# Edge flags read from PSUM instead of SBUF by the scans of a two-layer graph kernel

## Chip, cores and metric

One core of a Trainium2 chip runs the whole program. The metric is the device time of one execution in microseconds; the time of the kernel before is the median of three runs.

## What is computed

The reference applies four layers to `x` (2500 nodes, 256 features), with 80,000 edges sorted by destination: a graph attention layer with 4 heads, a mixture of experts, a graph attention layer with 8 heads and self loops, and a second mixture with a closing layer norm. The change touches the two attention layers. Cut to what matters, each does this per edge and head:

```python
scores = leaky_relu(e_s[src] + e_d[dst])
m  = segment_max(scores, dst)          # the largest score of each destination
ex = exp(scores - m[dst])
denom = segment_sum(ex, dst)
agg = segment_sum(ex[..., None] * h[src], dst) / denom
```

## The kernel before

Each layer handles its edges in three phases, written one after another in `edge_layer`. Nothing but semaphores orders them, so an engine enters the next phase as soon as its own part is through.

**Scores** (`edge_scores`). TensorE looks up the source score of every edge, VectorE picks it out. Meanwhile GpSimd gathers feature rows ahead of need: one indirect DMA fetches 128 rows of the table in DRAM (L934), eight of them fill a *quad* (1024 edges), and SyncE stores each quad back to DRAM in the order in which it will be read. The last rounds of these gathers are issued only after the score lookup's last result was picked: 32 gathers in the first layer, 64 in the second. They therefore start when the next phase starts.

**Weights** (`edge_weights`). Edges lie as 125 chunks, one to a partition, 640 edges along the free dimension. The largest score of each destination's run of edges comes from scans: `best[i] = max(best[i-1] + flag[i], score[i])`, where the flag is 0 inside a run and hugely negative where a run begins (`begin_flag`) or, going backwards, ends (`end_flag`). The flags are bfloat16 in SBUF, computed once. There is a group of `H` scans (4, then 8 heads) for each of five uses: forward over the scores, forward over the destination scores, forward again with the carries of the previous chunk, backward, and backward with carries. Two of the groups start from a constant, three from a per-partition scalar (`dst_start`, `carry_col`). Between them `carries()` turns the chunk borders over in TensorE, runs one small scan over 128 chunks (L1111, its flag operand `ps_pass` already read from PSUM) and turns the result back. Then come additions, the leaky relu, an exponential on ScalarE and transposes back. In this phase GpSimd issues the held gathers and after them those of the ring (L892), for the first quads of the next phase.

**Messages** (`pass_messages`). Steps of 512 edges: VectorE builds a selection matrix (L1333) and multiplies the gathered rows in a ring of 8 quads by the weights (L1347), TensorE multiplies the two (L1366, eight matmul instructions a step) and counts `summed` up, VectorE adds the result to the node sums (L1342). The step at which a slot of the ring is free again is read from a table, and GpSimd waits on it before it gathers into the slot:

```python
sums = (lambda quad: pool.wait_ge(between.summed, steps_through(nc, s, ENG.Pool, quad - g.order.free))) if q >= g.order.free else None
```

`order.free` is 3 in the first layer and 5 in the second: quads 0 to 2 (0 to 4) need no sum; quad 3 (5) waits until the two steps of quad 0 have been summed. From turn 1 on every second slot of the ring is filled from the staged rows by SyncE instead of by gathers; the last turns are all gathers again.

PSUM has eight banks. In the weights phase before the change, four hold the transposes and one each holds borders, passes and carries.

Of the kernel before, what the change touches and what calls it, by code (L numbers as in the profile page):

```python
# [36 lines left out]
ACT = mybir.ActivationFunctionType  # L37
# [3 lines left out]
P = 128  # L41
# [6 lines left out]
TB = 512  # L48
# [4 lines left out]
CL = CT * P  # L53
# [28 lines left out]
BIG = 1.0e30  # L82
# [513 lines left out]
def edge_scores(nc, s, block, between, stage, tag, edge, parts, node, node_dram, line, dst_line, dst_start, H, placed):  # L596
# [6 lines left out]
    with ExitStack() as ctx:  # L603
# [53 lines left out]
        @block.scalar  # L657
        def _(act):
            def load(two, b, first):
                if not first:  # L660
                    act.wait_ge(pair_in, two * 16)
                act.dma_start(pair[0:2, b, :, :].rearrange("p i e -> p (i e)"),
                              s.src_pair[:, bass.ds(two * (2 * ITEM * P), 2 * ITEM * P)]).then_inc(pair_in, 16)

            def keep(it, q, first):
                for half in range(2):
                    act.wait_ge(spread, it * 2 + (half + 1))
                    if half == 0 and not first:
                        act.wait_ge(hot_ready, it - (lanes - 1))
                    act.activation(rows[0:KEYS, q, half * HALF:(half + 1) * HALF], ps_b[(2 * q + half) % 4][0:KEYS, :],  # L670
                                   ACT.Copy).then_inc(rows_kept, 1)

            act.wait_ge(pair_zero, 1)
            load(0, 0, True)
            load(1, 1, False)
            for q in range(lanes):
                keep(q, q, True)
                if q % 2:
                    load(PAIRS + q // 2, q // 2, False)
            with act.Fori(1, NITEM // lanes - 1) as turn:  # L680
                for q in range(lanes):
                    keep(turn * lanes + q, q, False)
                    if q % 2:
                        load(turn * 2 + (PAIRS + q // 2), q // 2, False)
            for q in range(lanes):
                keep(NITEM - lanes + q, q, False)
            act.wait_ge(scattered, 16 * (NT + 1))
            act.dma_start(dst_line[:, :, :].rearrange("p l h -> p (l h)"), line[0:EP, :].rearrange("(c l) h -> c (l h)", l=CL)).then_inc(line_in, 16)

# [299 lines left out]
def edge_weights(nc, s, block, between, g, stage, picks, tag, edge, dst_line, dst_start, acc, best_weight, H, self_loops):  # L989
# [9 lines left out]
    with ExitStack() as ctx:  # L999
# [9 lines left out]
        border, carry_col = m.sb("border", [P, 2, H]), m.sb("carry_col", [P, 2, H])  # L1009
        carry_row = m.sb("carry_row", [H, 2, P + 1])  # L1010
        ps_t = [m.ps(f"ps_t{i}", [P, 4 * P]) for i in range(4)]
        ps_border, ps_pass, ps_carry = m.ps("ps_border", [P, 512]), m.ps("ps_pass", [P, 512]), m.ps("ps_carry", [P, 512])
        chain, turned, copied, scanned = (m.sem(n) for n in ("chain", "turned", "copied", "scanned"))
        border_ready, border_turned, carry_ready, carry_turned = (m.sem(n) for n in ("border_ready", "border_turned", "carry_ready", "carry_turned"))
        shifted, exp_ready, back_turned, back_copied = *(m.sem(n) for n in ("shifted", "exp_ready", "back_turned")), between.back_copied
# [9 lines left out]
        @block.gpsimd  # L1025
        def _(pool):
            for q in range(RQ):
                if q == RQ - STAGES:
                    stage.all_stored(pool)
                sums = (lambda quad: pool.wait_ge(between.summed, steps_through(nc, s, ENG.Pool, quad - g.order.free))) if q >= g.order.free else None  # L1030
                gather_quad(pool, s, g, 0, q, QUAD, sums)
# [31 lines left out]

        @block.scalar
        def _(act):
            for i in range(banks):
                act.wait_ge(turned, i + 1)
                act.activation(src_line.rearrange("p h l -> p (h l)")[:, i * 4 * P:(i + 1) * 4 * P], ps_t[i % 4][:, :], ACT.Copy).then_inc(copied, 1)
            def exponentials(part):
                line = src_line[:, part * GH:(part + 1) * GH, :]  # L1070
                act.wait_ge(shifted, part + 1)
                act.activation(line, line, ACT.Exp).then_inc(exp_ready, 1)

            exponentials(0)
            for i in range(CT * len(backs)):
                if i == CT * (len(backs) - 2) and groups == 2:
                    exponentials(1)
                act.wait_ge(back_turned, i + 1)
                (_, _, out, part), u = backs[i // CT], i % CT
                out = out[:, :, part * GH:(part + 1) * GH].rearrange("p (c t) x -> p t x c", t=CT)[:, u, :, :]  # L1080
                act.activation(out, ps_t[i % 4][:, :].rearrange("p (x c) -> p x c", c=P), ACT.Copy).then_inc(back_copied, 1)

        @block.vector
        def _(dve):
            link = Chain(dve, chain)
            link(dve.memset(carry_row[:, :, :], -BIG))

            for way, flag in enumerate((s.begin_flag, s.end_flag)):
                link(dve.tensor_reduce(pass_col[:, way:way + 1], flag[:, :], AX.X, ALU.min))
                link(dve.tensor_copy(pass_cols[:, way, :], pass_col[:, way:way + 1].broadcast_to([P, H])))  # L1090
            flip = slice(None, None, -1)
            heads_done = [0]

            def add_each(heads, head_op):

                for h in heads:
                    if heads_done[0] >= GH:
                        dve.wait_ge(by_head, heads_done[0] - GH + 1)
                    head_op(h).then_inc(by_head, 1)
                    heads_done[0] += 1  # L1100

            def scan(out, flag, line, first):
                dve.tensor_tensor_scan(out, flag, line, first, ALU.add, ALU.max).then_inc(scanned, 1)

            def carries(way):

                dve.wait_ge(border_turned, way + 1)
                order = slice(None) if way == 0 else flip
                run = carry_row[:, way, 1 - way:1 - way + P]
                link(dve.tensor_copy(run, ps_border[0:H, 0:P]))  # L1110
                link(dve.tensor_tensor_scan(run[:, order], ps_pass[0:H, 0:P][:, order], run[:, order], -BIG, ALU.add, ALU.max))  # L1111
                dve.sem_inc(carry_ready, 1)
                dve.wait_ge(carry_turned, way + 1)
                link(dve.tensor_copy(carry_col[:, way, :], ps_carry[:, 0:H]))


            for h in range(H):
                dve.wait_ge(copied, (h * CT + CT - 1) // 4 + 1)
                scan(best[:, h, :], s.begin_flag[:, :], src_line[:, h, :], -BIG)
            dve.wait_ge(scanned, H)  # L1120
            link(dve.tensor_copy(border[:, 0, :], best[:, :, CL - 1]))
            dve.sem_inc(border_ready, 1)
            dve.wait_ge(between.scattered, 16 * (NT + 1))
            dve.wait_ge(between.line_in, 16)
            for h in range(H):
                scan(dst[:, h, :], s.begin_flag[:, :], dst[:, h, :], dst_start[:, h:h + 1])
            carries(0)
            for h in range(H):
                scan(best[:, h, :], s.begin_flag[:, :], src_line[:, h, :], carry_col[:, 0, h:h + 1])
            dve.wait_ge(scanned, 3 * H)  # L1130
            dve.wait_ge(copied, banks)

            for h in range(H):
                scan(full[:, h, flip], s.end_flag[:, flip], best[:, h, flip], -BIG)
            dve.wait_ge(scanned, 4 * H)
            link(dve.tensor_copy(border[:, 1, :], full[:, :, 0]))
            dve.sem_inc(border_ready, 1)
            add_each(range(H), lambda h: dve.tensor_tensor(src_line[:, h, :], src_line[:, h, :], dst[:, h, :], ALU.add))
            carries(1)
            for h in range(H):  # L1140
                scan(full[:, h, flip], s.end_flag[:, flip], best[:, h, flip], carry_col[:, 1, h:h + 1])
            dve.wait_ge(scanned, 5 * H)

            for part in range(groups):
                heads = range(part * GH, (part + 1) * GH)
                add_each(heads, lambda h: dve.tensor_tensor(full[:, h, :], full[:, h, :], dst[:, h, :], ALU.add))
                if self_loops:
                    add_each(heads, lambda h: dve.scalar_tensor_tensor(out=full[:, h, :], in0=dst[:, h, :], scalar=2.0, in1=full[:, h, :], op0=ALU.mult, op1=ALU.max))
                for line in (full, src_line):
                    add_each(heads, lambda h: dve.scalar_tensor_tensor(out=line[:, h, :], in0=line[:, h, :], scalar=NEG, in1=line[:, h, :], op0=ALU.mult, op1=ALU.max))  # L1150
                add_each(heads, lambda h: dve.tensor_tensor(src_line[:, h, :], src_line[:, h, :], full[:, h, :], ALU.subtract))
                dve.wait_ge(by_head, heads_done[0])
                dve.sem_inc(shifted, 1)
# [1839 lines left out]
```

## Time and profile before

| | us |
|---|---|
| median of 3 runs (2309.78 to 2315.35) | 2314.72 |
| span of the profiled execution, the only time that is recorded for it | 2738.8 |
| first layer: weights phase on VectorE | 319.7 to 373.2 |
| first layer: message steps | 390.4 to 1066 |
| second layer: weights phase on VectorE | 1756.1 to 1866.9 |
| second layer: message steps | 1892.6 to 2436 |

A row of the profile names the engine, the source line and the tiles (out<-in). POOL is GpSimd, DVE VectorE, ACT ScalarE, PE TensorE, SP SyncE. A wait stands as the idle time in front of an instruction, with what ended it.

### The profile page before, as it was taken

What the parts mean: (1) busy time and instruction counts of PE and PEld (TensorE: products, weight loads), DVE (VectorE), ACT (ScalarE), POOL (GpSimd) and SP (SyncE); (2) the same over time, 40 slices, a digit from 0 to 9 for tenths busy, and PEclk for the clock granted to TensorE, in tenths of its full rate; (3) what the DMA queues carried; (4) which work ended last, traced back from release to release, by engine and by line L of the source; (5) the groups of instructions that cost most, each with busy time, mean ns of one, the idle gap of its engine ahead of it and who ended that gap; (6) DMA issues with size and microseconds to landing.
All of it is one profiled execution on the core that took longest, in us unless ns stands there. A gap on an engine that the chain in (4) does not pass through costs nothing. (4 is left out here: it accounts for less than half of the span.)

```text
span 2738.8 us, 38544 instructions
## 1 busy us (share of the span) xinstructions
PE 1679.5 (61%) x9983; PEld 1342.2 (49%) x9983; DVE 1652.3 (60%) x2687; ACT 833.9 (30%) x2134; POOL 1444.6 (53%) x1557
## 2 busy tenths in 40 slices
PE   4367534677655544486655777504477767767688
PEld 4255423455543433486544566403355545545577
DVE  6455763677654545676424655796366657668675
ACT  3144210000000000465212222205355545534454
POOL 3655676655656664526155555477665655530050
PEclk8599857788876776588777999856689888878899
DMA  4535544555423333344152545454555555331010
GB/s 137 183 101 159 178 140 123 170 174 157 120 81 92 95 92 106 112 142 131 51 175 81 163 154 160 161 190 128 157 166 170 172 164 158 106 101 32 4 43 31
DMA packets 132988, 346.47 MB, mean 127 GB/s; under 512 B 39881, under 2 KB 66521, under 8 KB 119347
## 3 DMA queue, kind: packets, MB, share of 16 engines
q0 software_dynamic: 66144, 180.94, 23.5%
q1 hardware_dynamic: 63407, 158.51, 16.5%
q10 hardware_dynamic: 3364, 6.16, 0.7%
q8 instruction: 31, 0.51, 0.1%
q14 instruction: 42, 0.34, 0.0%
HBM read 262.24 MB, written 83.28 MB: 126 GB/s over the span
## 5 line engine op out<-in xcount | busy, mean ns | idle before, releaser
L1366 PE MATMUL ms_ps_m<-ms_msg,ms_pick 128*128 128x260 f32 x1408 | 415.6, 458 | 287.1 <-issue 199.8
L892 POOL DMA_INDIRECT e_ring<-table,e_index x465 | 442.6, 952 | 252.2 <-issue 137.6
L1347 DVE TENSOR_TENSOR ms_msg<-e_ring,ms_ps_w 128x1040 f32<-128x1040 f32 (+1 forms) x352 | 436.6, 1240 | 141.8 <-issue 128.0
L1366 PEld LDWEIGHTS ms_ps_m<-ms_msg,ms_pick 128*128 128x128 f32 x1408 | 313.0, 229 | 389.7 <-issue 332.2
L1366 PE MATMUL ms_ps_m<-ms_msg,all_xn 128*128 128x272 f32 x1408 | 386.0, 437 | 191.5 <-issue 167.1
L892 POOL DMA_INDIRECT e_ring<-table,l_index x369 | 353.9, 959 | 227.3 <-issue 111.1
L1366 PEld LDWEIGHTS ms_ps_m<-ms_msg,all_xn 128*128 128x128 f32 x1408 | 290.0, 212 | 287.3 <-issue 218.9
L767 PE MATMUL sc_ps_e<-sc_keys,sc_hot 125*128 125x100 bf16 (+1 forms) x3840 | 322.7, 241 | 168.6 <-DVE all_xn L712 141.7
L767 PEld LDWEIGHTS sc_ps_e<-sc_keys,sc_hot 125*128 125x128 bf16 x3840 | 276.8, 104 | 238.8 <-issue 123.4
L934 POOL DMA_INDIRECT w_staged<-table,l_stage_index x256 | 257.3, 1005 | 183.5 <-issue 66.9
L670 ACT ACTIVATE sc_rows<-sc_ps_b 125x512 bf16<-125x512 f32 x320 | 171.2, 598 | 433.6 <-PE sc_ps_b L755 251.8
L712 DVE TENSOR_REDUCE all_xn<-sc_ps_e 128x800 f32 (+1 forms) x240 | 234.7, 984 | 108.8 <-remote 64.2
L1292 ACT ACTIVATE ms_ps_w<-all_xn 128x16 f32 x176 | 33.0, 187 | 660.0 <-DVE ms_msg L1347 386.8
L1342 DVE TENSOR_TENSOR all_acc<-all_acc,ms_ps_m 128x260 f32 (+1 forms) x352 | 149.9, 426 | 134.0 <-issue 68.1
L1333 DVE SCALAR_TENSOR_TENSOR ms_pick<-graph_dst_col,graph_tile_base,ms_ps_lane 128x512 f32<-128x512 f32 x176 | 130.8, 743 | 134.8 <-issue 129.5
L934 POOL DMA_INDIRECT e_ring<-table,e_stage_index x160 | 159.3, 996 | 94.7 <-PE sc_ps_e L767 49.0
L707 DVE TENSOR_SCALAR sc_hot<-sc_rows,all_node_of 125x1024 bf16<-125x1024 bf16 x160 | 80.5, 504 | 140.2 <-PE sc_ps_e L767 88.9
L1333 DVE SCALAR_TENSOR_TENSOR all_xn<-graph_dst_col,graph_tile_base,ms_ps_lane 128x256 f32<-128x256 f32 x176 | 83.8, 476 | 117.5 <-issue 116.5
L755 PE MATMUL sc_ps_b<-sc_pair,sc_which 128*128 (+1 forms) x320 | 109.0, 422 | 47.9 <-DMA sc_pair<-src_pair 24.5
L1297 ACT ACTIVATE ms_gap<-graph_lane_row,ms_offset 128x128 f32<-128x128 f32 x352 | 120.4, 389 | 14.8 <-issue 11.2
L2688 POOL TENSOR_TENSOR all_xn<-all_xn,last_b 128x256 f32<-128x256 f32 x20 | 19.4, 1009 | 186.1 <-DVEq L2630 186.1
L1305 ACT ACTIVATE all_xn<-ms_gap,ms_one 128x256 f32<-128x256 f32 x176 | 89.1, 506 | 12.1 <-DMA dst_scores<-all_score 7.7
(513 smaller groups left out, 2743.3 us busy)
## 6 DMA issues: line engine op xcount, KB each, us to landing
ahead<-w_staged SPq DMA_DIRECT2D x32, 1056.0 KB
e_ring<-ahead SPq DMA_DIRECT2D x32, 1056.0 KB
ahead<-e_ring SPq DMA_DIRECT2D x20, 1040.0 KB
e_ring<-ahead SPq DMA_DIRECT2D x20, 1040.0 KB
e_ring<-table,e_index POOLq DMA_INDIRECT x465
all_acc<-ahead SPq DMA_DIRECT2D x27, 256.0 KB
ahead<-all_acc SPq DMA_DIRECT2D x27, 256.0 KB
e_ring<-table,l_index POOLq DMA_INDIRECT x369
```

Source lines behind the costliest of these rows:

```text
L670: act.activation(rows[0:KEYS, q, half * HALF:(half + 1) * HALF], ps_b[(2 * q + half) % 4][0:KEYS, :], ACT.Copy).then_inc(rows_kept, 1)
L712: dve.tensor_reduce(edge[:, bass.ds(it * ITEM + sub * SL, SL), :], found, AX.X, ALU.max).then_inc(picked, 1)
L755: pe.matmul(ps_b[(2 * i + half) % 4][:, :], which[:, :], b[:, i, half * HALF:(half + 1) * HALF], start=True, stop=True).then_inc(spread, 1)
L767: mm = pe.matmul(ps_e[lane][:, t * SLOT:t * SLOT + C], hot[0:KEYS, q % HOTS, cols], keys[0:KEYS, part, :, :].rearrange("p g h -> p (g h)") ...
L892: pool.indirect_dma_start(out=g.ring[:, slot * QUAD + i // GT, i % GT, :], out_offset=None, in_=s.table[:, :], in_offset=bass.IndirectOffs ...
L934: pool.indirect_dma_start(out=stage.rows[:, b, t, :], out_offset=None, in_=s.table[:, :], in_offset=bass.IndirectOffsetOnAxis(ap=stage.ind ...
L1297: wide = act.activation(gap[:, t - OURS, :], s.lane_row[:, :], ACT.Abs, bias=offset[:, t:t + 1])
L1305: act.activation(pick[:, b, OURS:GT, :], gap[:, :, :], ACT.Relu, scale=-1.0, bias=one[:, 0:1]).then_inc(late_pick_ready, 1)
L1333: dve.scalar_tensor_tensor(out=pick[:, b, 0:OURS, :], in0=s.dst_col[:, bass.ds(group * GT, GT)][:, 0:OURS].unsqueeze(2).broadcast_to([P, O ...
L1342: dve.tensor_tensor(into, into, ps_m[(q - LATE) % DEPTH][:, 0:W], ALU.add).then_inc(added, 1)
L1347: dve.tensor_tensor(msg[:, b, :, 0:R].rearrange("p t (h o) -> p t h o", h=H), ring[:, bass.ds(slot, 1), :, :].rearrange("p a t (h o) -> p ...
L1366: mm = pe.matmul(ps_m[b][:, 0:W], pick[:, b, t, :], msg[:, b, t, :], start=t == 0, stop=t == GT - 1)
```

## The change

ScalarE copies both flag arrays into PSUM as float32 at the start of its weights phase, and all five groups of scans take their flag operand from there. Borders, passes and carries now share one bank, which frees two; the flags take three (`TB` is 512, so `ps_flags` is 128 x 1536 float32; `CL` is 640). These three banks held the spread ids of the score phase, so ScalarE first waits until it has itself copied all of those out (`rows_kept`); the wait stands in front of a DMA that it also issues. The two reductions over the flags (L1089) still read them in SBUF.

```diff
             for q in range(lanes):
                 keep(NITEM - lanes + q, q, False)
+            act.wait_ge(rows_kept, NITEM * 2)
             act.wait_ge(scattered, 16 * (NT + 1))
             act.dma_start(dst_line[:, :, :].rearrange("p l h -> p (l h)"), line[0:EP, :].rearrange("(c l) h -> c (l h)", l=CL)).then_inc(line_in, 16)
...
-        ps_border, ps_pass, ps_carry = m.ps("ps_border", [P, 512]), m.ps("ps_pass", [P, 512]), m.ps("ps_carry", [P, 512])
+        ps_small = m.ps("ps_small", [P, 512])
+        ps_border, ps_pass, ps_carry = ps_small[:, 0:P], ps_small[:, P:2 * P], ps_small[:, 2 * P:2 * P + H]
+        ps_flags = m.ps("ps_flags", [P, 3 * TB])
+        begin_flag, end_flag = ps_flags[:, 0:CL], ps_flags[:, CL:2 * CL]
+        flags_kept = m.sem("flags_kept")
...
         def _(act):
+            act.activation(begin_flag, s.begin_flag[:, :], ACT.Copy).then_inc(flags_kept, 1)
+            act.activation(end_flag, s.end_flag[:, :], ACT.Copy).then_inc(flags_kept, 1)
             for i in range(banks):
...
+            dve.wait_ge(flags_kept, 2)
             for h in range(H):
                 dve.wait_ge(copied, (h * CT + CT - 1) // 4 + 1)
-                scan(best[:, h, :], s.begin_flag[:, :], src_line[:, h, :], -BIG)
+                scan(best[:, h, :], begin_flag, src_line[:, h, :], -BIG)
...
             for h in range(H):
-                scan(dst[:, h, :], s.begin_flag[:, :], dst[:, h, :], dst_start[:, h:h + 1])
+                scan(dst[:, h, :], begin_flag, dst[:, h, :], dst_start[:, h:h + 1])
...
             for h in range(H):
-                scan(full[:, h, flip], s.end_flag[:, flip], best[:, h, flip], -BIG)
+                scan(full[:, h, flip], end_flag[:, flip], best[:, h, flip], -BIG)
```

The two groups with carries are edited alike.

## Rows read from the trace of the kernel before

**Rows 1.** The page: each engine's busy time, share of the span and instructions.

```profile
PE 1679.5 (61%) x9983; PEld 1342.2 (49%) x9983; DVE 1652.3 (60%) x2687; ACT 833.9 (30%) x2134; POOL 1444.6 (53%) x1557
```

**Rows 2.** Message phases in two windows: busy time and count of each engine.

```profile
390.00:460.00 70.00, 39.96 (x112) 29.52 (x112) 30.48 (x40) 2.62 (x14) 46.08 (x50) 0.70 0.35 92
1905.00:1975.00 70.00, 32.55 (x104) 24.03 (x104) 24.81 (x38) 24.07 (x85) 45.57 (x50) 0.70 0.44 130
```

**Rows 3.** Timeline of GpSimd, second layer: start, us, what, idle before.

```profile
1763.81 1.08 POOL L934 DMA_INDIRECT w_staged<-table,l_stage_index  x1 [0.31 <-issue]
...
1774.15 1.14 POOL L934 DMA_INDIRECT w_staged<-table,l_stage_index  x1 [0.30 <-issue]
...
1912.23 0.94 POOL L892 DMA_INDIRECT e_ring<-table,l_index  x1 [0.30 <-issue]
...
1919.43 0.22 POOL L861 COPY l_index<-graph_src_col 128x32 int32<-128x32 int32 x1
```

**Rows 4.** Windows of the scans, staging gathers alone: us, POOL busy (count).

```profile
322.08:346.84 24.76, 19.34 (x17) 0.58 0.53 172
353.42:359.30 5.88, 4.66 (x5) 0.50 0.45 140
1758.49:1805.88 47.39, 37.15 (x33) 0.55 0.52 160
1817.51:1829.19 11.68, 9.24 (x9) 0.50 0.56 176
```

**Rows 5.** The source line of the scans, L1103: ns min/median/max, first and last start.

```profile
L1103 DVE TENSOR_TENSOR_SCAN e_dst_line<-graph_begin_flag,e_dst_start,e_dst_line x12: 1527/1528/1553, 328.1 to 1780.2; 128x640 f32<-128x640 bf16 x12
...
L1103 DVE TENSOR_TENSOR_SCAN all_xn<-graph_end_flag,e_weight x8: 1466/1468/1492, 1794.7 to 1804.4; 128x640 f32<-128x640 bf16 x8
```

**Rows 6.** VectorE groups of the second weights phase: busy, mean ns.

```profile
L1150 DVE SCALAR_TENSOR_TENSOR all_xn<-all_xn 128x640 f32<-128x640 f32 x8 | 6.1, 815 | 0.0
...
L1111 DVE TENSOR_TENSOR_SCAN wt_carry_row<-wt_ps_pass,wt_carry_row 8x128 f32<-8x128 f32 x2 | 0.8, 411 | 0.1
```

**Rows 7.** The page's groups whose operand lies in PSUM.

```profile
L1347 DVE TENSOR_TENSOR ms_msg<-e_ring,ms_ps_w 128x1040 f32<-128x1040 f32 (+1 forms) x352 | 436.6, 1240 | 141.8 <-issue 128.0
...
L712 DVE TENSOR_REDUCE all_xn<-sc_ps_e 128x800 f32 (+1 forms) x240 | 234.7, 984 | 108.8 <-remote 64.2
...
L1342 DVE TENSOR_TENSOR all_acc<-all_acc,ms_ps_m 128x260 f32 (+1 forms) x352 | 149.9, 426 | 134.0 <-issue 68.1
```

**Rows 8.** Timeline of ScalarE where the first and second weights phases begin.

```profile
307.27 1.09 ACT L670 ACTIVATE sc_rows<-sc_ps_b 125x512 bf16<-125x512 f32 x2
320.67 3.16 ACT L1068 ACTIVATE all_acc<-wt_ps_t 128x512 f32<-128x512 f32 x5 [12.31 <-PE wt_ps_t L1041]
...
1742.48 0.59 ACT L670 ACTIVATE sc_rows<-sc_ps_b 125x512 bf16<-125x512 f32 x1
1756.88 4.12 ACT L1068 ACTIVATE all_acc<-wt_ps_t 128x512 f32<-128x512 f32 x8 [13.81 <-PE wt_ps_t L1041]
```

**Rows 9.** The source line of the DMA behind the new wait, L688.

```profile
L688 ACTq DMA_DIRECT2D e_dst_line<-line x2: 366/368/369, 307.0 to 1742.2; - x2
...
DMA to landing us min/median/max: 9.2/9.2/9.2
```

**Rows 10.** First layer, timelines of GpSimd (end of quad 2, quad 3) and TensorE.

```profile
398.28 0.95 POOL L892 DMA_INDIRECT e_ring<-table,e_index  x1 [0.30 <-issue]
403.26 0.95 POOL L892 DMA_INDIRECT e_ring<-table,e_index  x1 [4.03 <-PE ms_ps_m L1366]
...
391.80 8.36 PE L1366 MATMUL ms_ps_m<-ms_msg,ms_pick 128*128 128x260 f32 x24 [11.49 <-DVE ms_msg L1347]
```

**Rows 11.** Second layer: GpSimd (end of quad 4, quad 5) and TensorE.

```profile
1903.94 0.94 POOL L892 DMA_INDIRECT e_ring<-table,l_index  x1 [0.30 <-issue]
1909.72 0.94 POOL L892 DMA_INDIRECT e_ring<-table,l_index  x1 [4.84 <-remote]
...
1893.95 6.63 PE L1366 MATMUL ms_ps_m<-ms_msg,all_xn 128*128 128x272 f32 x16 [17.87 <-ACT all_xn L1305]
```

More of the change, by code:

```diff
@@ L1125, in _ @@
             for h in range(H):
-                scan(dst[:, h, :], s.begin_flag[:, :], dst[:, h, :], dst_start[:, h:h + 1])
+                scan(dst[:, h, :], begin_flag, dst[:, h, :], dst_start[:, h:h + 1])
             carries(0)
             for h in range(H):
-                scan(best[:, h, :], s.begin_flag[:, :], src_line[:, h, :], carry_col[:, 0, h:h + 1])
+                scan(best[:, h, :], begin_flag, src_line[:, h, :], carry_col[:, 0, h:h + 1])
             dve.wait_ge(scanned, 3 * H)
@@ L1140, in _ @@
             for h in range(H):
-                scan(full[:, h, flip], s.end_flag[:, flip], best[:, h, flip], carry_col[:, 1, h:h + 1])
+                scan(full[:, h, flip], end_flag[:, flip], best[:, h, flip], carry_col[:, 1, h:h + 1])
             dve.wait_ge(scanned, 5 * H)
```

## The prediction, made before the changed kernel was run

> **What bounds the kernel now.** I read the page first, then windows over the two message phases, then the timelines of the weights phases engine by engine. The page shows no engine above 61% [rows 1], so no busy share answers the question; the stage has to be read by its waits. In the message phase the reader is to see that GpSimd is the steady engine: in a window of 70 us it starts 50 instructions in either layer, while VectorE is busy 30.5 and 24.8 us and TensorE 40.0 and 32.6 [rows 2]. A gather alone takes 0.94 us with 0.30 us in front of it, a period of 1.25 us [rows 3], and a quad of eight takes 10 us. So just after the weights phase the layer goes at the pace of the gathers. An earlier gather stream would make the whole layer earlier, provided that nothing else holds the stream.
>
> In the weights phase two chains run side by side. VectorE goes through scans and additions, and its end starts the message phase. GpSimd issues held gathers, then ring gathers, with no wait but its own. The chains meet again at quad 3 of the first layer and quad 5 of the second, where GpSimd waits for the sum of quad 0.
>
> **What the change moves on GpSimd.** Beside the scans a gather takes 1.08 us or 1.14 us instead of 0.94 [rows 3], with the same 0.30 in front. The first value belongs to scans that start from a constant, the second to those that start from a scalar, and 1.38 and 1.44 us are close to the scans' own 1.47 and 1.53 us less their overlap: one gather per scan. In the message phase, where each VectorE instruction takes an operand from PSUM (L1333, L1342, L1347), the gather is at 0.94. The reading is that a gather is held until the running scan ends, and that an operand in PSUM lifts that. The Trainium skill says the same in "SBUF — State Buffer", section "Who interferes with whom": a VectorE instruction with two SBUF inputs contends with a GpSimd instruction that reads SBUF, and one with at most one SBUF input does not. By that rule the slowdown goes away completely here.
>
> How much the stream gains: the four windows hold 17+5 and 33+9 entries, of which each window cuts two, so 20 and 40 whole gathers in 30.6 and 59.1 us [rows 4]. At 1.25 us, plus an index copy of 0.22 us and its gap [rows 3], they would take 25.4 and 50.4 us. GpSimd therefore gains **5.2 us in the first layer and 8.7 us in the second**. The additions and relus after the scans keep two SBUF inputs and keep their slowdown.
>
> **What it moves on VectorE.** The scan takes 1468 ns from a constant, 1528 ns from a scalar [rows 5]. To compare it with the small scan L1111, which has its flags in PSUM as float32 and takes 411 ns for 128 elements [rows 6], I need the rate: L1347 and L1342 take 1240 ns for 1040 elements and 426 ns for 260 [rows 7], 1.044 ns an element, and a scan at twice that, 2.09. What is left is 132 ns for the large scan in SBUF and 144 ns for the small one in PSUM. One rate fits both, and the fixed part differs by 12 ns. Other rows agree: L1150, all in SBUF, 815 ns for 640 elements, 147 ns fixed [rows 6]; L1347, 155 ns. Reading across a bank border costs nothing visible: L712 reads 800 elements over two banks in 984 ns, 149 ns fixed [rows 7].
>
> The bounds: below, zero. A scan faster than before I exclude, since small and large scan have one rate with either type and place. Above, if the small scan hides something, I keep 60 ns, the difference between the two kinds of scan and the only surcharge of an operand that the rows show: 20 and 40 scans make 3.6 us. Between them the 8 and 12 ns are the nearest rows: **0.5 us** in all.
>
> A rule that speaks against the change stands in the Trainium skill, "VectorE: DVE Perf Modes", section "The TRN2 errata — SBUF-src ops pay a fixed extra latency per instruction". It puts the fixed part at 58 cycles for SBUF and 120 for PSUM; by it a scan would be 65 ns longer and the 60 scans 3.9 us. The trace differs: it has 8 to 12 ns [rows 5 to 7].
>
> **What it adds on ScalarE.** Two copies of 640 elements, each near the 0.6 us of a 512-element copy, so 1.5 us in all. ScalarE sits idle 12.3 us and 13.8 us before its first transposed bank [rows 8]; the copies lie there, and the first scan comes later still. Without that cover they would cost 1.5 us a layer. The new wait on `rows_kept` puts the DMA of `dst_line` behind the last two copies, from 307.0 to 308.4 us and from 1742.2 to 1743.1 us [rows 8, 9]. It lands 9.2 us after its issue [rows 9], so by 318 and 1753 us. Its readers, the second group of scans, begin at 328.1 us and, seven periods before 1780.2, at 1770 us [rows 5]. Nothing is late. Behind the waiting DMA on ScalarE stand only the flag copies. Sharing one bank among border, pass and carry adds no wait: TensorE writes each only after VectorE has read the one before.
>
> **The sum.** What counts is how far quad 3 and quad 5 can start earlier.
>
> In the profiled execution GpSimd is already early: it ends quad 2 at 399.2 and waits 4.0 us; it ends quad 4 at 1904.9 and waits 4.8 us [rows 10, 11]. What it waits for depends on the start of the message phase, which is VectorE's and does not move. Here the 5.2 and 8.7 us only make the waits longer: 9.2 and 13.5 us. The gain is zero, and the cost 0.5 us.
>
> The median is 424 us below this span, so the unprofiled runs have less delay somewhere, and the waits may be shorter there. TensorE ends the 24 matmuls of three steps at 400.2, two steps at two thirds of that, 397.4 to 398.5, and yet GpSimd goes on only at 403.3. In the second layer 16 matmuls, two steps, end at 1900.6 and GpSimd goes on at 1909.7 [rows 10, 11]. If the release came with the end of the second step plus 0.3 us, quad 3 would now start at 399.5 and then at 398.6, a gain of 0.9; quad 5 now at 1905.2, then at 1900.9, a gain of 4.3. Together 5.2 us. I take the middle of 0 and 5.2, less 0.5: **2.1 us**, 2314.7 - 2.1 = **2312.6 us**, its own range 2309 to 2316. In the profile the same sum gives a span of 2739, no more than 5 below.
>
> **Rivals.**
> - *The stream is not held at all.* If in unprofiled runs the sum of quad 0 comes 8 us before GpSimd needs it, the whole 5.2 + 8.7 us pass through: 2314.7 - 13.9 + 0.5 = 2301 us. For it: GpSimd sets the pace afterwards [rows 2]. Against it: quads 3 and 5 would start at 394.3 and 1896.5, 2.5 us after TensorE's first matmul, and one step alone takes 2.8 and 3.3 us [rows 10, 11].
> - *PSUM reads cost a fixed surcharge.* Scans lengthen by 60 ns and the gathers gain nothing at the gate, because the gate moves with VectorE: 3.6 us slower, 2318.3 us. It decides when the surcharge exceeds some 40 ns a scan. Against it stand the 12 ns.
> - *The large scan runs slower per element from PSUM.* A third cycle for each of 640 elements (1.04 ns) is 0.67 us a scan, 60 scans 40 us: 2355 us. Against it: the small scan's rate, and L712.
> - *The hold on the gathers is not lifted*, because it comes from the scalar or the output: no change, 2314.7 us. Against it: L1333 takes a scalar, all three instructions of a message step but for the PSUM operand are like the scans, and the gathers beside them are at 0.94 [rows 3].
>
> **Chances.** Forecast 0.58, stream free (wholly or by more than half) 0.18, fixed surcharge 0.09, slower rate or another loss of that size 0.07, hold not lifted 0.08. A measurement tells 0.3%, 6.9 us, from no change. Faster by more: 0.18 and 0.02 of the forecast, 0.20. Slower by more: 0.07 and 0.03 of the surcharge, 0.10. The rest, 0.70, within. The range 2302 to 2319 takes in most of the free stream and the surcharge.
>
> **What would show it.** Right: the scans at 1468 and 1528 ns within 15; gathers beside the scans at 0.94 with none at 1.08 or 1.14; the first ring gather 5 and 8 to 9 us earlier against the start of the scans; an idle time of about 9 and 13 us before quads 3 and 5; the first message multiplication no earlier. Wrong: the first multiplication moves, a scan's duration moves by over 20 ns, or quads 3 and 5 start earlier by more than 5 us.

## The result and the profile after

| | before | after |
|---|---|---|
| first comparison, median us | 2314.6 | 2299.4 |
| second (`c1_after`) | 2318.7 | 2308.5 |
| third (`c2_after`) | 2314.8 | 2301.1 |

The ratios are 0.994 [0.9921, 0.9959], 0.9962 [0.9936, 0.9989] and 0.9935 [0.9913, 0.9957]. The change makes the kernel 9 to 15 us faster. The forecast had 2.1 us, and the first comparison's 2299.4 us lies below its range; the rival in which GpSimd's stream is not held by the sums had 13.4 us.

The profile after has a span of 2294.8 us. The profile of before on which the forecast rests has 2738.8 us, 424 us above the median, and it turned out to be a poor witness of how the engines stand to one another. A second profile of the unchanged kernel (`e0_before`, below) has 2309.1 us, and it is that one with which the changed kernel is compared.

First the waits of GpSimd in the first layer's message phase. The columns are the total wait, how often, and the longest. Before, in the stretched execution:

```profile
POOL e_ring L892 <- issue: 137.6, 435, 2.4
POOL e_ring L892 <- PE ms_ps_m L1366: 70.8, 18, 9.3
```

After:

```profile
POOL e_ring L893 <- issue: 136.9, 451, 2.4
POOL e_ring L893 <- PE ms_ps_m L1374: 3.2, 11, 0.3
```

The 137 us of "issue" are the 0.30 us in front of each gather. The 70.8 us of waiting for sums is what [rows 10] showed a piece of, and it is not there after the change: the longest wait is 0.3 us, no more than the gap that stands there anyway. GpSimd never waits at the gate, here or in the second layer. The unchanged kernel's second profile, below, shows that this is not the change's doing. It is the other side that waits. VectorE at the start of the first layer's message phase, after:

```profile
289.89 4.59 DVE L1327 MEMSET all_acc<- 128x5440 f32 x1 [10.40 <-ACT ms_ps_lane L1316]
296.01 0.75 DVE L1341 SCALAR_TENSOR_TENSOR ms_pick<-graph_dst_col,graph_tile_base,ms_ps_lane 128x512 f32<-128x512 f32 x1 [1.53 <-issue]
311.86 1.24 DVE L1355 TENSOR_TENSOR ms_msg<-e_ring,ms_ps_w 128x1040 f32<-128x1040 f32 x1 [15.10 <-SPq L1280]
```

and at the start of the second:

```profile
1539.18 0.47 DVE L1341 SCALAR_TENSOR_TENSOR all_xn<-graph_dst_col,graph_tile_base,ms_ps_lane 128x256 f32<-128x256 f32 x1
1547.70 1.25 DVE L1355 TENSOR_TENSOR ms_msg<-e_ring,ms_ps_w 128x1056 f32<-128x1056 f32 x1 [8.06 <-SPq L1280]
```

VectorE is ready for the first multiplication and stands for 15.1 and 8.1 us, until the first quad of rows is in the ring (L1280 is SyncE's step that passes the rows on). In the forecast's profile it could begin at once in the first layer, at 390.4. On the page this wait stands in the group of L1355, as the idle time behind the bar: 338 us of waiting for rows, where the same group in the stretched profile had 141.8 us idle and 128.0 of them "issue" [rows 7]:

```profile
L1355 DVE TENSOR_TENSOR ms_msg<-e_ring,ms_ps_w 128x1040 f32<-128x1040 f32 (+1 forms) x352 | 436.1, 1239 | 341.6 <-SPq L1280 338.1
L893 POOL DMA_INDIRECT e_ring<-table,e_index x465 | 440.2, 947 | 141.5 <-issue 137.2
```

What the change does to the gathers is seen in a window of 65 us over the second layer's scans (count, busy, mean ns, idle before them). The unchanged kernel, second profile:

```profile
L934 POOL DMA_INDIRECT w_staged<-table,l_stage_index x46 | 51.2, 1113 | 13.8 <-issue 13.4 <-DMA w_staged<-table,l_stage_index 0.3
```

The changed kernel, same window (1412 to 1477 us):

```profile
L935 POOL DMA_INDIRECT w_staged<-table,l_stage_index x53 | 50.5, 954 | 16.0 <-issue 15.7 <-DMA w_staged<-table,l_stage_index 0.3
```

The counts include gathers that the window cuts, so the size is better taken from the means. Above 0.95 us each, 46 gathers of 1113 ns lose 7.5 us and 53 of 954 ns lose 0.2: 7.3 us less in this window, and 8.1 us less over the whole stretch from the first scan to the last. The forecast had 8.7 from [rows 4]. In the first layer's window (226 to 266 us) 28 gathers of 1147 ns become 31 of 978, in `c2_after` 32 of 1006: 4.6 and 3.7 us less, where the forecast had 5.2.

In the first layer a part of this is given back at once. From the last scan to the ring's first gather, unchanged kernel (262.5 to 301 us) and changed (265.7 to 300 us):

```profile
L934 POOL DMA_INDIRECT e_ring<-table,e_stage_index x29 | 29.0, 1001 | 8.7 <-issue 8.7
```

```profile
L935 POOL DMA_INDIRECT e_ring<-table,e_stage_index x24 | 26.0, 1085 | 7.2 <-issue 7.2
```

The earlier stream meets the additions and relus at another point and loses 3.2 us there instead of 1.5. Other profiles show the same, 1000 or 1001 ns wherever the first layer's scans read SBUF, 1085 to 1088 ns in the reruns of the change and in `e2_first_layer_only`. So some 2.5 us are left in the first layer and 8 in the second.

The scans themselves, after (min/median/max ns):

```profile
L1110 DVE TENSOR_TENSOR_SCAN e_dst_line<-wt_ps_flags,e_dst_start,e_dst_line x12: 1526/1527/1551, 234.4 to 1428.5; 128x640 f32<-128x640 f32 x12
L1110 DVE TENSOR_TENSOR_SCAN all_xn<-wt_ps_flags,e_weight x8: 1460/1463/1491, 1442.9 to 1452.6; 128x640 f32<-128x640 f32 x8
```

1527 and 1463 ns against 1528 and 1468 [rows 5]: the operand in PSUM costs these scans nothing. And ScalarE, with its two copies and the idle time behind them:

```profile
218.88 0.71 ACT L1071 ACTIVATE wt_ps_flags<-graph_begin_flag 128x640 f32<-128x640 bf16 x1 [0.45 <-ACT sc_rows L670]
219.53 0.69 ACT L1072 ACTIVATE wt_ps_flags<-graph_end_flag 128x640 f32<-128x640 bf16 x1
226.65 0.60 ACT L1075 ACTIVATE all_acc<-wt_ps_t 128x512 f32<-128x512 f32 x1 [6.43 <-PE wt_ps_t L1046]
```

They end 6.4 us before ScalarE has anything else to do.

### The profile page after: what moved, and what is told of

Its sections match the earlier page's. It is cut to its first block and busy times, and to the rows that moved or that the text cites. A ratio compares the mean times of both kernels' runs of the same rounds, so it can differ in the third digit from the quotient of the medians.

```text
span 2294.8 us, 38473 instructions
## 1 busy us (share of the span) xinstructions
PE 1597.4 (70%) x9905; PEld 1294.3 (56%) x9983; DVE 1644.1 (72%) x2687; ACT 834.9 (36%) x2138; POOL 1451.8 (63%) x1557
## 5 line engine op out<-in xcount | busy, mean ns | idle before, releaser
L1355 DVE TENSOR_TENSOR ms_msg<-e_ring,ms_ps_w 128x1040 f32<-128x1040 f32 (+1 forms) x352 | 436.1, 1239 | 341.6 <-SPq L1280 338.1
L1374 PE MATMUL ms_ps_m<-ms_msg,ms_pick 128*128 128x260 f32 x1408 | 408.5, 448 | 196.5 <-DVE ms_msg L1355 113.1
L1374 PEld LDWEIGHTS ms_ps_m<-ms_msg,ms_pick 128*128 128x128 f32 x1408 | 303.9, 224 | 301.1 <-issue 247.2
L1374 PE MATMUL ms_ps_m<-ms_msg,all_xn 128*128 128x272 f32 x1408 | 378.9, 432 | 106.1 <-issue 80.8
L1374 PEld LDWEIGHTS ms_ps_m<-ms_msg,all_xn 128*128 128x128 f32 x1408 | 283.1, 208 | 201.7 <-issue 142.8
L935 POOL DMA_INDIRECT w_staged<-table,l_stage_index x256 | 266.3, 1040 | 86.6 <-issue 65.3
L768 PE MATMUL sc_ps_e<-sc_keys,sc_hot 125*128 125x100 bf16 (+1 forms) x3840 | 291.9, 230 | 21.3 <-DVE all_xn L713 18.4
L768 PEld LDWEIGHTS sc_ps_e<-sc_keys,sc_hot 125*128 125x128 bf16 x3840 | 256.2, 98 | 68.9 <-DVE all_xn L713 24.6
L935 POOL DMA_INDIRECT e_ring<-table,e_stage_index x160 | 160.9, 1006 | 48.6 <-issue 44.2
L2696 POOL TENSOR_TENSOR all_xn<-all_xn,last_b 128x256 f32<-128x256 f32 x20 | 19.4, 1006 | 175.1 <-DVEq L2638 175.1
L756 PE MATMUL sc_ps_b<-sc_pair,sc_which 128*128 (+1 forms) x242 | 82.5, 401 | 46.0 <-DMA sc_pair<-src_pair 29.5
```

The source lines that it names most:

```text
L768: mm = pe.matmul(ps_e[lane][:, t * SLOT:t * SLOT + C], hot[0:KEYS, q % HOTS, cols], keys[0:KEYS, part, :, :].rearrange("p g h -> p (g h)") ...
L935: pool.indirect_dma_start(out=stage.rows[:, b, t, :], out_offset=None, in_=s.table[:, :], in_offset=bass.IndirectOffsetOnAxis(ap=stage.ind ...
L1355: dve.tensor_tensor(msg[:, b, :, 0:R].rearrange("p t (h o) -> p t h o", h=H), ring[:, bass.ds(slot, 1), :, :].rearrange("p a t (h o) -> p ...
L1374: mm = pe.matmul(ps_m[b][:, 0:W], pick[:, b, t, :], msg[:, b, t, :], start=t == 0, stop=t == GT - 1)
```

## The experiments

Two theories stood at the start. **A, the stream:** the start of the ring's gathers sets the layer's end, GpSimd never waits for sums, and the time gained is the hold that is taken off the gathers. **B, the gate:** the sum of quad 0 still holds the stream, and the gain comes from elsewhere (another start of the message phase, or other behaviour of VectorE or ScalarE).

**The kernel before, once more.** No edit.

> The kernel before once more, for a second profile. The trace that the prediction read has a span of 2738.8 us where the timed runs take 2314.6; the changed kernel's has 2294.8 and 2299.4. If that first trace was stretched by something of its own, a new one has a span within 10 us of 2312, no idle time of 4 us before quads 3 and 5, and VectorE waiting some 20 us for the rows of quad 0 in the first layer (15.1 us of the changed kernel plus 5.2) and some 17 in the second (8.1 plus 8.7). If the gate that the prediction saw is real, the idle times of 4.0 and 4.8 us before quads 3 and 5 are there again.

2310.9 us, span 2309.1: this profile is not stretched. GpSimd's waits for sums from the first ring gather of the first layer to its last, 301 to 885 us:

```profile
POOL e_ring L892 <- PE ms_ps_m L1366: 3.0, 10, 0.3
```

In the second layer they are 1.8 us in six, again none above 0.3. VectorE's first multiplications of the two layers:

```profile
313.04 1.24 DVE L1347 TENSOR_TENSOR ms_msg<-e_ring,ms_ps_w 128x1040 f32<-128x1040 f32 x1 [19.43 <-SPq L1272]
...
1563.44 1.25 DVE L1347 TENSOR_TENSOR ms_msg<-e_ring,ms_ps_w 128x1056 f32<-128x1056 f32 x1 [24.25 <-SPq L1272]
```

The unchanged kernel too waits for rows, 19.4 and 24.3 us (20 and 17 were expected; the 7 us too many are taken up below); after the change it is 15.1 and 8.1. The first scan and the first ring gather of the second layer, here and after the change:

```profile
1406.25 1.49 DVE L1103 TENSOR_TENSOR_SCAN e_weight<-graph_begin_flag,all_acc 128x640 f32<-128x640 bf16 x1
...
1549.88 0.98 POOL L892 DMA_INDIRECT e_ring<-table,l_index  x1 [0.79 <-POOL l_index L861]
```

```profile
1406.76 1.49 DVE L1110 TENSOR_TENSOR_SCAN e_weight<-wt_ps_flags,all_acc 128x640 f32<-128x640 f32 x1
...
1534.95 1.48 POOL L893 DMA_INDIRECT e_ring<-table,l_index  x1 [0.79 <-POOL l_index L862]
```

That is 143.6 us before and 128.2 after; in the first layer it is 76.0 and 71.7. From the first to the last ring gather it is the same in both, 584.1 and 584.2 us in the first layer, 466.3 and 467.2 in the second, and the eleven profiles other than the stretched one all lie within 584.1 to 584.4 and 466.3 to 467.4. From the second layer's last ring gather to the program's end it is 292 to 294 us in each of them. So whatever comes off ahead of the ring's first gather comes off the end. That is what theory A says.

**Float32 flags that stay in SBUF.** ScalarE's copies, the shared bank and the waits remain; only the place of the flags is undone.

```diff
-        ps_flags = m.ps("ps_flags", [P, 3 * TB])
+        ps_flags = m.sb("ps_flags", [P, 2 * CL])
```

> The changed kernel with its float32 copies of the flags in SBUF instead of PSUM; the rest of the change stays. Theory (two SBUF operands of a scan hold the gathers): the gathers beside the scans are back at 1.08 and 1.14 us and the time is that of before, 2312 to 2317 us. Rival (the float32 type, or the rearranged banks and waits, bring the gain): 2297 to 2302 us.

Ratio 1.0006 [0.999, 1.0023]: the whole gain is gone. In the first layer's window the gathers are as before the change:

```profile
L935 POOL DMA_INDIRECT e_ring<-table,e_stage_index x28 | 32.1, 1146 | 8.4 <-issue 8.1 <-DMA e_ring<-table,e_stage_index 0.3
```

What helps is the place in PSUM, not the type, the copies or the bank. Its profiled execution, at 2300.6 us, is the fastest of its 13 (median 2314.2), so its profile is used for durations only. It had none of the long holds described in the last section, and 88 gathers between the second layer's first scan and the ring where `e0_before` has 97.

**The first layer alone, the second alone.**

```diff
+        begin_used, end_used = (begin_flag, end_flag) if H == 4 else (s.begin_flag[:, :], s.end_flag[:, :])
...
-                scan(best[:, h, :], begin_flag, src_line[:, h, :], -BIG)
+                scan(best[:, h, :], begin_used, src_line[:, h, :], -BIG)
```

and the other four groups alike; with `H == 8` for the second.

> Only the first layer's scans read the flags from PSUM, the second layer's read SBUF. Theory (each us of the gather stream is a us of the kernel): 5.2 of 13.9 us, so 5.2 to 5.7 us below before, about 2309 us. Prediction's gate: under 1 us gained here. Rival (one thing outside the scans brings the gain): 15 us gained here as well.

> Only the second layer's scans read the flags from PSUM. Theory: 8.7 of 13.9 us, so 8.7 to 9.5 us below before, about 2305.5 us, and with the first-layer variant the two gains add up to that of the whole change (15.2). Prediction's gate: about 4 us gained. Rival (outside the scans): 15 us.

Ratios 0.9973 [0.996, 0.9986] and 0.9944 [0.9927, 0.9961], that is 6.2 us (3.2 to 9.3) and 13.0 us (9.0 to 17.0). Both layers give something and the second more, in the order that the traces have (some 2.5 and 8 us). The two ratios add up to 19.2 us, more than the whole change gave and more than the 15.2 expected; the plain medians, 2310.2 and 2302.4 beside 2313.2, give 3.1 and 10.9. Both intervals begin a little above what the gathers account for in the traces, and the runs do not show where the rest comes from. Under theory B the first layer would have given 0.9 us at most.

**The change again.**

> The changed kernel again, as the reference for the three kernels that stand beside it: 2296 to 2302 us, 0.993 to 0.995 of before.

> The changed kernel a second time, to size the change. If what counts is only the hold that the scans no longer put on the gathers, the traces so far give 6.9 less 4.4 us in the first layer and 20.7 less 13.8 us in the second, 9.4 us in all, a ratio of 0.996. If it is what the windows of the forecast gave, 13.9 us, the ratio is 0.994.

0.9962 and 0.9935, 8.8 and 15.0 us by the ratios; the first missed the 0.993 to 0.995 that was expected of it. This doesn't tell 9.4 from 13.9; the three comparisons together give about 13. What the traces account for is nearer the lower figure, some 2.5 and 8 us.

**Every scan of the first group twice.** VectorE gets 5.5 us more work in the first layer and 11.1 in the second, all of it with the flags in PSUM.

```diff
             dve.wait_ge(scanned, H)
+            for h in range(H):
+                scan(best[:, h, :], begin_flag, src_line[:, h, :], -BIG)
+            dve.wait_ge(scanned, 2 * H)
```

The later waits on `scanned` count `H` more.

> The changed kernel with its first group of scans done twice: 4 and 8 scans more at a period of 1.38 us, 5.5 and 11.1 us more on VectorE, their flags in PSUM, so no gather is held. Theory (VectorE waits for the rows of quad 0, 15.1 us in the first layer and 8.1 in the second): the first layer hides it all, the second 8.1 of 11.1, so 3 us slower than the changed kernel, 2302 us. Rival (VectorE's chain sets the start of the message phase and with it the time): 16.6 us slower, 2316 us.

Ratio 0.9942 [0.9916, 0.9967], as fast as the change without it (0.9962 beside it); 3 us more had been expected. VectorE's wait for the first rows takes the extra work up:

```profile
310.54 1.24 DVE L1358 TENSOR_TENSOR ms_msg<-e_ring,ms_ps_w 128x1040 f32<-128x1040 f32 x1 [7.36 <-SPq L1283]
```

7.4 us instead of 15.1. In the second layer the first multiplication now starts without waiting for rows, and the next wait for them is down to 4.7 us from 6.7: the 3 us that the expectation left uncovered go into the waits that follow. The start of the message phase on VectorE is not what sets the time. If VectorE or the gate were the bound, this kernel would be up to 16.6 us slower.

**Time put on GpSimd alone**, in front of the ring's gathers: 20 small memsets in the first layer, 34 in the second.

```diff
+            for i in range(20 if H == 4 else 34):
+                pool.memset(between.idle[:, :], 0.0).then_inc(filler, 1)
+                pool.wait_ge(filler, i + 1)
             for q in range(RQ):
```

`between.idle` is a new tile of 128 x 128, `filler` a new semaphore.

> The changed kernel with 20 and 34 memsets of 128 x 128 on GpSimd ahead of the ring's first gathers, each some 0.26 us with its gap: 5.2 and 8.8 us of GpSimd time put back where the change took it away. Theory: the time of before comes back, 14 us slower than the changed kernel, 2313 us. Prediction's gate or a chain on VectorE: 0 to 2 us slower.

Ratio 1.0007 [0.9981, 1.0032]: the gain is gone. The median is 9.6 us above that of the changed kernel beside it, for 14.0 us put in (14 were expected); the two intervals allow for anything from 2 to 19 us. On GpSimd (start, us):

```profile
299.05 5.20 POOL L1034 MEMSET e_idle<- 128x128 f32 x20
304.42 0.21 POOL L862 COPY e_index<-graph_src_col 128x32 int32<-128x32 int32 x1 [0.17 <-POOL e_idle L1034]
305.42 0.99 POOL L893 DMA_INDIRECT e_ring<-table,e_index  x1 [0.79 <-POOL e_index L862]
```

The first ring gather is 5.3 us later than after the change, for 20 memsets that take 5.2 us. With the slack at the gate that the forecast saw, they would have cost 0 to 2 us. Together the two experiments bear out theory A: time on VectorE costs nothing here, and time on GpSimd brings back the time of before. That it costs all of itself is within the noise, not shown to the us.

**The leaky relu by way of PSUM.** The relus after the scans (L1158) still take two operands from SBUF. Here ScalarE writes 0.2 x, in pieces of 512 elements, into the three banks of the flags, which are dead by then, and VectorE takes the larger of x in SBUF and that.

```diff
-                for line in (full, src_line):
-                    add_each(heads, lambda h: dve.scalar_tensor_tensor(out=line[:, h, :], in0=line[:, h, :], scalar=NEG, in1=line[:, h, :], op0=ALU.mult, op1=ALU.max))
...
+                for i in range(2 * PIECES):
+                    j = part * 2 * PIECES + i
+                    dve.wait_ge(copied, banks + j + 1)
+                    part_of = piece((full, src_line)[i // PIECES], part, i % PIECES)
+                    dve.tensor_tensor(part_of, part_of, slots[j % 3], ALU.max).then_inc(scanned, 1)
```

> The changed kernel with the leaky relu (two SBUF operands, both the line itself) split: ScalarE writes 0.2 x into the three banks of the flags, no longer needed by then, and VectorE takes the maximum of SBUF and PSUM. Theory: the gathers beside it fall from 1.17 to 0.95, some 4 in the first layer and 8 in the second, and the one of 8.57 us in the second layer has no cause left: 2 to 12 us faster than the changed kernel, 2288 to 2298 us, since VectorE's longer chain is within its wait. Rival (VectorE's chain sets the time): each piece now waits for ScalarE, 3 to 8 us slower.

> The version in which ScalarE writes the scaled scores of the leaky relu to PSUM, a second time and beside the changed kernel. Theory: GpSimd's stream sets the time, so the 6 to 8 us of hold that this takes out of the second layer come off the changed kernel's time, a ratio of 0.992 to 0.993 to the kernel before and 0.3 to 0.4% under the changed kernel. Rival: the first time was luck of the holds, and it equals the changed kernel.

Ratios 0.9903 [0.9876, 0.9931] and 0.989 [0.9869, 0.9911]; beside it, on the same chip, the changed kernel had 0.9962 [0.9936, 0.9989] and 0.9935 [0.9913, 0.9957]. In both comparisons the intervals lie apart, the second time barely. By the medians it is 13.4 and 10.3 us faster than the changed kernel, more than the 6 to 8 us expected the second time. In the traces the gathers between the second layer's last scan and the ring lose 4.0 and 3.8 us above 0.95 each, where those of the changed kernel lose 12.4 to 13.1, of which 7.6 are one long hold (last section); in the first layer they lose 2.0 instead of 3.2 to 3.5. This version beats both kernels, with medians of 2295.1 and 2290.8 us, though VectorE loses time to ScalarE in it:

```profile
1507.20 5.03 DVE L1169 SCALAR_TENSOR_TENSOR all_xn<-e_dst_line,all_xn 128x640 f32<-128x640 f32 x4
1516.50 3.08 DVE L1175 TENSOR_TENSOR all_xn<-all_xn,wt_ps_flags 128x512 f32<-128x512 f32 x5 [4.26 <-ACT wt_ps_flags L1086]
```

VectorE stands 4.3 us for the first pieces, which costs nothing, and from 1513.3 to 1524.5 us the gathers beside these pieces all take 0.94 to 0.96 us.

## Why the prediction was wrong

**What failed is the gate.** The step reads: "What counts is how far quad 3 and quad 5 can start earlier", with a gain of 0 from the profiled execution and 5.2 us from a guess at the undisturbed one. Both ends took it that GpSimd waits for the sum of quad 0. In the eleven profiles whose spans agree with the timed executions it does not; the longest wait for a sum is 0.3 us in each. After the change TensorE's first matmuls are these:

```profile
313.24 6.26 PE L1374 MATMUL ms_ps_m<-ms_msg,ms_pick 128*128 128x260 f32 x16 [26.68 <-DVE ms_msg L1355]
```

These sixteen are the two steps of quad 0, and they end at 319.5. Quad 3 comes after 24 gathers, 30 us behind the ring's first at 300.1, so at about 330: the sum is there 10 us early. In the second layer quad 5 comes 50 us behind 1535.0, the sum of quad 0 some 20 us behind it. So nothing holds the stream's gain back from the end. The step held back 11.3 of the 13.9 us, and the forecast missed the first comparison's 15.2 us by 13.1; the gate is by far the largest part of that.

The argument against the right rival was that quads 3 and 5 "would start at 394.3 and 1896.5, 2.5 us after TensorE's first matmul". But the place of that matmul is not given by itself: it follows VectorE's first multiplication, which waits for the rows, and that starts 11.8 or 11.9 us behind the ring's first gather in every profile of a first layer but the one that was read. The price of this rival was right but for a few us, its chance of 0.18 was too low. And the range's lower end, 2302, stood just above the rival's 2301, though the text says that it takes in most of it.

In the stretched profile VectorE came late to this point, so the rows were there and GpSimd had run ahead to the gate. Two things were there to be seen. A span 424 us over the median says that something is slower in this execution, and the order of two engines at a meeting point, a matter of 4 us, cannot be read from it. And the pages name the engine: "issue" is time in which an engine stands before an instruction and waits for nothing that the profile shows. The group of L1333, stretched profile and `e0_before`:

```profile
L1333 DVE SCALAR_TENSOR_TENSOR ms_pick<-graph_dst_col,graph_tile_base,ms_ps_lane 128x512 f32<-128x512 f32 x176 | 130.8, 743 | 134.8 <-issue 129.5
```

```profile
L1333 DVE SCALAR_TENSOR_TENSOR ms_pick<-graph_dst_col,graph_tile_base,ms_ps_lane 128x512 f32<-128x512 f32 x176 | 131.0, 745 | 2.0 <-issue 1.5
```

Over the whole program VectorE has 484 us of such time in the stretched profile and 3 to 6 us in each of the eleven others, while its instructions take as long as ever. [rows 7] had 128.0 us of it on L1347 and 68.1 on L1342, and the prediction read only the durations there. The gathers kept their 1.25 us, so GpSimd got ahead. What held VectorE up in that execution stays open.

**Point by point.**
- *What bounds the kernel:* right. GpSimd at a period of 1.25 us sets the pace; `e5_gpsimd_filler` shows it, as does the 338 us that VectorE waits for rows after the change.
- *The hold on the gathers, and that PSUM lifts it:* right, and `e1_flags_f32_sbuf` puts it down to the place of the operand. With the flags in PSUM the mean gather beside the scans takes 954 ns. The rule cited from the Trainium skill ("SBUF — State Buffer", "Who interferes with whom") holds here with that number, against 1113 ns before.
- *The size, 5.2 and 8.7 us:* beside the scans about right, 4.6 and 3.7 us in the first layer and 7.3 to 8.1 in the second. What the sum left out is that the earlier stream meets the additions and relus at another point, which takes some 2 us back in the first layer. The forecast only said that they keep their slowdown.
- *VectorE's scans, 0.5 us:* the 12 ns a scan did not appear (1527 for 1528 ns, 1463 for 1468), nor did the 65 ns that the Trainium skill's "VectorE: DVE Perf Modes" ("The TRN2 errata — SBUF-src ops pay a fixed extra latency per instruction") would give; the measurement decides. It would have cost nothing either way, as `e4_scans_twice` shows: the forecast charged VectorE's time to the path, and it lies beside it.
- *ScalarE's copies and the wait on `rows_kept` hidden:* right. 0.7 us each where 0.75 was put, with 6.4 and 12.3 us idle behind them.
- *Signs of the forecast:* an idle time of 9 and 13 us before quads 3 and 5 did not come; the first ring gathers 4.3 us earlier against the scans did (5 forecast), though one gather fewer stands in that stretch. A sign of being wrong came: VectorE's first multiplication, which was not to move, starts 4.3 and 16 us earlier against the first scan than in `e0_before`, because it follows the rows. The second layer's 15.4 us between first scan and ring are more than the 8 to 9 forecast. Some 8 us of it are the hold during the scans; the rest is that the two executions did not enter the phase alike: 97 gathers stood between the first scan and the ring before the change, 91 after, and that number is between 88 and 98 in all profiles but the stretched one.

That last point is also why single profiles differ. The staging gathers of the second layer have 36.4 us above 0.95 us each in `e0_before` and 23.1 after; on the page:

```profile
L934 POOL DMA_INDIRECT w_staged<-table,l_stage_index x256 | 279.6, 1092 | 86.0 <-issue 61.5
```

```profile
L935 POOL DMA_INDIRECT w_staged<-table,l_stage_index x256 | 266.3, 1040 | 86.6 <-issue 65.3
```

The difference of 13.3 us here, with 1.3 in the first layer's, makes 14.6; the spans differ by 14.3. So close a match is luck. Some 5 us of the difference arose before the first scan, where the kernels are alike and the profiles differ with no pattern (8 to 17 us are lost there). And the span less what the staging gathers lose is 2262.5 to 2270.5 us in ten of the profiles, all but the stretched one and that with the filler: what these gathers lose, the program loses, to within some 8 us.

## What to carry to other kernels

Before two chains are compared at the point where they meet, check that the profiled execution has the time that is measured; where it does not, take the order of the chains from neither side and give each order its full chance. When a stream of small instructions on one engine sets the pace, look for what its neighbours' operands do to each of them: here the longer instruction, the scan, took an operand in PSUM at no cost to itself. To learn which of two chains decides, put idle work on each in turn, and enough of it to stand clear of the noise: the 14 us here were read only to within 8.

## What the runs showed of the hardware

**A gather beside VectorE instructions with two operands in SBUF keeps step with them.** Alone it has a period of 1.25 us. Beside scans it has 1.38 or 1.44, the scans' own spacing. Beside the relus, which start every 0.735 us, it has 1.47 (1.17 and 0.30), two of them. Beside the additions of 1.23 us it has 1.25 and looks undisturbed, until it misses one and takes 2.06 us.

**It can also be shut out for long.** The changed kernel on GpSimd:

```profile
1505.00 2.06 POOL L935 DMA_INDIRECT w_staged<-table,l_stage_index  x1 [0.30 <-issue]
1507.36 8.57 POOL L935 DMA_INDIRECT w_staged<-table,l_stage_index  x1 [0.30 <-issue]
1516.24 0.95 POOL L935 DMA_INDIRECT w_staged<-table,l_stage_index  x1 [0.30 <-issue]
```

and VectorE in the same stretch:

```profile
1506.21 3.01 DVE L1158 SCALAR_TENSOR_TENSOR all_xn<-all_xn 128x640 f32<-128x640 f32 x4
1509.15 3.02 DVE L1158 SCALAR_TENSOR_TENSOR all_acc<-all_acc 128x640 f32<-128x640 f32 x4
1512.10 3.01 DVE L1159 TENSOR_TENSOR all_acc<-all_acc,all_xn 128x640 f32<-128x640 f32 x4
```

One gather takes 8.57 us and ends at 1515.9, 0.8 us after twelve relus and subtractions, each with both operands in SBUF, are through at 1515.1. The same run of twelve one part earlier did not do this. It happened in eight of the eleven later profiles, changed or not, always 8.6 or 9.7 us long, and never in the two of the relu by way of PSUM. That suggests that it hangs on where the gather happens to start, and it may be a part of the spread between executions of one kernel; neither was tried. What decides whether a gather is let in between two such instructions stays open.
